# A graph layer and expert layers in one kernel: token lists made sixteen pairs at a time, with a reordered opening and four buffers in the last stage

## The diff under test

In the opening, POOL takes rstd ahead of dinv, DVE does the range work between the degree count and the row scales, the count has 30 steps in place of 32, and ACT makes three float32 rows of seven in place of four. The one-hot matrices of sixteen pairs are made by two DVE instructions, and ACT multiplies the token numbers into one of them. In the last stage there are four buffers for gathered rows and for sums in place of two, and the choices of the second tile of a step are added in two halves.

```diff
-NB = CPAD // OH
+NB = 2 * -(-CHUNKS // (2 * OH))
-Z_ACT = 4
+Z_ACT = 3
+CB = 4 * TOP
+BATCHES = -(-T * TOP // CB)
...
-        yk, x1r, acc, gs_s, hhs, hls = views(arena, [
-            ((2, TOP, D), F32), ((2, D), F32), ((2, D), F32), ((UNITS, SB), F32), ((UNITS, SB), F16), ((UNITS, SB), F16)])
+        yk = b2r.rearrange("p e d -> p (e d)").rearrange("p (a k d) -> p a k d", a=4, k=TOP)
+        x1r, acc, gs_s, hhs, hls = views(arena, [
+            ((2, D), F32), ((4, D), F32), ((UNITS, SB), F32), ((UNITS, SB), F16), ((UNITS, SB), F16)])
...
+            pool.wait_ge(s_ssq, T)
+            pool.tensor_scalar(veps[:, :], ssq[:, :], 1.0 / D, EPS, ALU.mult, ALU.add).then_inc(s_veps, 1)
+            pool.wait_ge(s_veps, 1)
+            pool.tensor_tensor(rstd[:, :], veps[:, :], mhalf[:, :], ALU.pow).then_inc(s_rstd, 1)
             pool.wait_ge(s_degs, 1)
             pool.tensor_tensor(dinv[:, :], deg[:, :], mhalf[:, :], ALU.pow).then_inc(s_dinv, 1)
-            pool.wait_ge(s_veps, 1)
-            pool.tensor_tensor(rstd[:, :], veps[:, :], mhalf[:, :], ALU.pow).then_inc(s_rstd, 1)
...
+            pool.iota(iota_r, [[1, P], [0, CB]], base=0, channel_multiplier=0, allow_small_or_imprecise_dtypes=True).then_inc(s_bc, 1)
...
-                        pool.wait_ge(s_yused, TOP * (t - 2) + k + 1)
+                        pool.wait_ge(s_yused, TOP * (t - 4) + k + 1)
...
-            def places(t, g, wait):
-                for k in range(TOP):
-                    if wait:
-                        dve.wait_ge(s_inv, t * TOP + k + 1 - TOP)
-                    nc.vector.tensor_scalar(oh_r[:, k, :], iota16[:, :], r_f[:, bass.ds(t, 1), k:k + 1].rearrange("p a k -> p (a k)"), None, ALU.is_equal)
-                    nc.vector.tensor_scalar(oh_b[:, k, :], iota_b, b_f[:, bass.ds(t, 1), k:k + 1].rearrange("p a k -> p (a k)"),
-                                            vcol[:, bass.ds(t - g * TG, 1)], ALU.is_equal, ALU.mult).then_inc(s_ohr, 1)
...
+            def places(i):
+                b, at, n = i % 2, i * CB, min(CB, T * TOP - i * CB)
+                if i >= 2:
+                    dve.wait_ge(s_inv, i - 1)
+                nc.vector.tensor_tensor(oh_r[:, b, :, 0:n], iota_r[:, :, 0:n], r_h[:, at:at + n].unsqueeze(1).to_broadcast([P, P, n]), ALU.is_equal).then_inc(s_ohr, 1)
+                nc.vector.tensor_tensor(oh_b[:, b, 0:n, :], iota_b.unsqueeze(1).to_broadcast([P, n, RB]),
+                                        b_h[:, at:at + n].unsqueeze(2).to_broadcast([P, n, RB]), ALU.is_equal).then_inc(s_ohb, 1)
...
-            def step_s(s, nq, next_nq, wait):
-                base(s - 1, 2, wait)
-                choices(s - 1, 0)
+            def step_s(s, par, nq, next_nq, wait):
+                base(s - 1, 1 - par, 2, wait)
+                choices(s - 1, 1 - par, 0, range(TOP))
                 hidden_s(s, range(0, KH), nq)
-                choices(s - 1, 1)
+                choices(s - 1, 1 - par, 1, range(0, TOP // 2))
                 hidden_s(s, range(KH, UNITS), nq)
                 low_s(s + 1, next_nq)
+                choices(s - 1, 1 - par, 1, range(TOP // 2, TOP))
...
+            for i in range(BATCHES):
+                act.wait_ge(s_ohr, i + 1)
+                if i >= 2:
+                    act.wait_ge(s_inv, i - 1)
+                for t in range(i * CB // TOP, min(T, (i + 1) * CB // TOP)):
+                    c = t * TOP % CB
+                    last = nc.scalar.activation(oh_v[:, i % 2, :, c:c + TOP], oh_r[:, i % 2, :, c:c + TOP], ACT.Copy, scale=vcol[:, t % TG:t % TG + 1])
+                last.then_inc(s_ohv, 1)
...
-                        pe.wait_ge(s_ohr, t * TOP + k + 1)
-                        nc.tensor.matmul(o, oh_r[:, k, :], oh_b[:, k, :], start=False, stop=False).then_inc(s_inv, 1)
+                pe.wait_ge(s_ohb, i + 1)
+                pe.wait_ge(s_ohv, i + 1)
+                for c in range(min(CB, T * TOP - i * CB)):
+                    mm = nc.tensor.matmul(o, oh_v[:, i % 2, :, c], oh_b[:, i % 2, c, :], start=False, stop=False)
+                mm.then_inc(s_inv, 1)
```

More of the change, by code:

```diff
@@ L48 @@
 MAX_FROM, SPLIT_FROM = 2, 29
-assert ROUTED_SB % 2 == 0 and SHARED == 2 and EXPERTS % 2 == 0 and T == 2 * SHARED_SB - 1 and SHARED_SB % 2 == 1 and KH * D == WL and SPLIT_FROM % 2 == 1 and MAX_FROM == 2 and SPLIT_FROM >= MAX_FROM + NE + 4 and SPLIT_FROM + NE + 2 == T
+assert ROUTED_SB % 2 == 0 and SHARED == 2 and EXPERTS % 2 == 0 and T == 2 * SHARED_SB - 1 and T % 4 == 1 and EXPERTS == 4 * TOP and SHARED_SB % 2 == 1 and KH * D == WL and SPLIT_FROM % 2 == 1 and MAX_FROM == 2 and SPLIT_FROM >= MAX_FROM + NE + 4 and SPLIT_FROM + NE + 2 == T
 assert GROUPS == 4 and 2 * RB <= 512
-assert PACK == 2 and CPAD >= CHUNKS + RING and CPAD % RING == 0 and NB % 2 == 0 and T == GRP * GRP
+assert PACK == 2 and CPAD >= CHUNKS + RING and CPAD % RING == 0 and NB * OH <= CPAD and T == GRP * GRP
 def gnn_ffn(nc, x, src_cols, dst_cols, dst_rows, w_t, b_cols, gamma_cols, beta_cols, gate_t, w1, b1_cols, w2, b2, out):
@@ L160, in gnn_ffn @@
         nb2 = sb("nb2", [P, 2], F32)
-        idx4 = sb("idx4", [P, 2, TOP], I32)
+        idx4 = sb("idx4", [P, 4, TOP], I32)
         idx2 = sb("idx2", [P, 2, 2], I32)
@@ L195, in gnn_ffn @@
         G = (T, EXPERTS)
-        (probs, hot, tmp_a, tmp_b, cum_a, cum_b, rank_s, mask16, rev16, top_v, vec_a, vec_b, r_f, b_f, tval,
-         oh_r, oh_b, iota_b, vcol, ebt, iota_sb) = views(big16, [
+        (probs, hot, tmp_a, tmp_b, cum_a, cum_b, rank_s, mask16, rev16, top_v, vec_a, vec_b, r_f, r_h, b_h,
+         oh_r, oh_v, oh_b, iota_r, iota_b, vcol, ebt, iota_sb) = views(big16, [
             (G, F32), ((TOP,) + G, F32), (G, F32), (G, F32), (G, F32), (G, F32), (G, F32), (G, F16), (G, F32), ((TOP, T), F32),
-            ((TOP, T), F32), ((TOP, T), F32), ((T, TOP), F32), ((T, TOP), F32), ((T,), F32),
-            ((TOP, P), F16), ((TOP, RB), F16), ((RB,), F16), ((TG,), F32), ((ROUTED_SB, EXPERTS), F32), ((ROUTED_SB,), F32)])
+            ((TOP, T), F32), ((TOP, T), F32), ((T, TOP), F32), ((T * TOP,), F16), ((T * TOP,), F16),
+            ((2, P, CB), F16), ((2, P, CB), F16), ((2, CB, RB), F16), ((P, CB), F16), ((RB,), F16), ((TG,), F32), ((ROUTED_SB, EXPERTS), F32), ((ROUTED_SB,), F32)])
         (tot_e, pre_e, pre_e2, blk_e) = views(arena[:, 10240:], [((EXPERTS,), F32), ((EXPERTS,), F32), ((EXPERTS,), F32), ((EXPERTS,), I32)])
@@ L264, in gnn_ffn @@
         s_ohr = sem("s_ohr")
+        s_ohb = sem("s_ohb")
+        s_ohv = sem("s_ohv")
         s_inv = sem("s_inv")
@@ L296, in gnn_ffn @@
         s_i4 = sem("s_i4")
-        s_yk0 = sem("s_yk0")
-        s_yk1 = sem("s_yk1")
+        s_yk = [sem(f"s_yk{j}") for j in range(4)]
         s_fl0 = sem("s_fl0")
@@ L301, in gnn_ffn @@
         s_yused = sem("s_yused")
-        s_ost0 = sem("s_ost0")
-        s_ost1 = sem("s_ost1")
+        s_ost = [sem(f"s_ost{j}") for j in range(4)]
         s_wraw, s_wst, s_xr, s_x1st, s_xnst = [s_wraw0, s_wraw1], [s_wst0, s_wst1], [s_xr0, s_xr1], [s_x1st0, s_x1st1], [s_xnst0, s_xnst1]
-        s_wl, s_bst, s_yk, s_fl, s_ost = [s_wl0, s_wl1], [s_bst0, s_bst1], [s_yk0, s_yk1], [s_fl0, s_fl1], [s_ost0, s_ost1]
+        s_wl, s_bst, s_fl = [s_wl0, s_wl1], [s_bst0, s_bst1], [s_fl0, s_fl1]
         s_dst = sem("s_dst")
@@ L445, in _, with store_out @@
                     sp.dma_start(wsb[:, j, :], wtab[bass.ds(2 * i + j, 1)].rearrange("e p n -> p (e n)")).then_inc(s_wl[j], 16)
-            def store_out(t, q):
+            def store_out(t, q, par):
                 sp.wait_ge(s_yused, TOP * t + TOP)
-                sp.dma_start(xt(out, t), acc[:, q, :]).then_inc(s_ost[q], 16)
+                sp.dma_start(xt(out, t), acc[:, 2 * par + q, :]).then_inc(s_ost[2 * par + q], 16)
             def refill(s, w, xs_nq, x1_nq):
@@ L460, in refill @@
                 for q in range(2):
-                    store_out(2 * s - 2 + q, q)
+                    store_out(2 * s - 2 + q, q, w)
             with sp.Fori(1, SHARED_SB // 2) as h:
@@ L467, in _ @@
             refill(SHARED_SB - 1, 1, 0, 1)
-            store_out(T - 1, 0)
-            for j in range(2):
-                sp.wait_ge(s_ost[j], 16 * ((T + 1 - j) // 2))
+            store_out(T - 1, 0, 0)
+            for j in range(4):
+                sp.wait_ge(s_ost[j], 16 * ((T + 3 - j) // 4))
         @block.gpsimd
@@ L586, in gather4 @@
                 if wait:
-                    pool.wait_ge(s_yk[j], 32 * (t - 2 - j) + 64)
+                    pool.wait_ge(s_yk[j], 16 * (t - j))
                     pool.sem_inc(s_go, 1)
@@ L594, in gather4 @@
                     if wait:
-                        pool.wait_ge(s_yused, TOP * (t - 2) + k + 1)
+                        pool.wait_ge(s_yused, TOP * (t - 4) + k + 1)
                         pool.sem_inc(s_go, 1)
                     pool.indirect_dma_start(yk[:, j, k, :], None, btab, bass.IndirectOffsetOnAxis(ap=idx4[:, j, k:k + 1], axis=0)).then_inc(s_yk[j], 16)
-            for t in range(2):
+            for t in range(4):
```

(71 more changed lines are left out.)

## What the kernel has to compute

```python
x = x + _L0_gnn_ref(_layernorm(x), edge_index, W, b, gamma, beta)   # 6250 nodes of 512; 106250 edges
x = x + _L0_ffn_ref(_layernorm(x), gate_w, re_*, se_*)              # 16 routed experts, 2 shared
...
# _L0_gnn_ref
deg = segment_sum(ones, col); dinv = rsqrt(deg)
out = segment_sum((dinv[row] * dinv[col])[:, None] * (x @ W.T)[row], col) + b
return gelu(batch_norm(out)) + identity
...
# _L0_ffn_ref
top_v, top_i = top_k(softmax(x @ gate_w.T), 4); top_v = softmax(top_v)
routed = sum over e of combine[:, e] * mlp_e(x)                     # only the 4 chosen of 16 count
shared = (mlp_0(x) + mlp_1(x)) / 2
return routed + shared
```

## Where the time went without the edit

| | PE | DVE | ACT | POOL | PE clock, of full | DMA share |
|---|---|---|---|---|---|---|
| profiled execution, 2793.09 us (span 2791.1), busy us | 2103.8 | 1646.6 | 889.6 | 1403.4 | | |
| 100 to 200 us (end of the opening) | 5.82 | 63.46 | 54.49 | 18.03 | 1.00 | 0.37 |
| 1620 to 1735 us (end of routing, token lists) | 73.75 | 109.38 | 0.00 | 0.00 | 0.50 | 0.00 |
| 1760 to 2430 us (routed stage) | 656.57 | 403.36 | 333.93 | 226.55 | 0.99 | 0.59 |
| 2460 to 2780 us (last stage, 23 steps) | 279.69 | 226.31 | 123.64 | 211.75 | 0.96 | 0.83 |

### Its profile

How to read it: one execution, slowest core, us unless ns; L and a number is a source line. 1 busy time by engine, 2 the same in 40 slices (tenths; PEclk the granted TensorE clock), 3 DMA queues, 4 the chain that set the end, 5 groups by cost and what they waited for, 6 DMA issues and landing times.

```text
span 2791.1 us, 56737 instructions
## 1 busy us (share of the span) xinstructions
PE 2103.8 (75%) x13430; PEld 1343.0 (48%) x13431; DVE 1646.6 (59%) x4033; ACT 889.6 (32%) x1823; POOL 1403.4 (50%) x1532
## 2 busy tenths in 40 slices
PE   7406677777766666776688537799999999988887
PEld 7403334333433333333566412576676676655564
DVE  8673544443335444452788798465666566556676
ACT  8360111111111011111676400345454444433343
POOL 1217777777777777774444200333333333256665
PEclk9998999988998888889555555899999999999999
DMA  6067888877777888884444500656656656578887
GB/s 219 0 246 224 274 262 266 278 252 220 228 215 257 293 284 293 286 276 154 147 158 162 215 0 16 245 183 196 195 189 199 195 184 195 182 236 268 264 281 232
DMA packets 232905, 590.86 MB, mean 212 GB/s; under 512 B 30640, under 2 KB 49968, under 8 KB 228144
## 3 DMA queue, kind: packets, MB, share of 16 engines
q0 software_dynamic: 99840, 327.24, 38.1%
q1 hardware_dynamic: 66816, 139.34, 14.1%
q10 hardware_dynamic: 66224, 124.01, 12.5%
HBM read 455.20 MB, written 135.27 MB: 212 GB/s over the span
## 4 chain that ended last, share of the span: by engine, by line
PE 37%; issue 19%; DVE 15%; DMA 12%; POOL 11%; DVEq 4%; ACT 2%; POOLq 1%; ACTq 0%; SPq 0%
PE bank L1489 11%; PE bank L1507 10%; DMA arena<-ytab,idx 9%; POOL arena L518 7%; PE bank L1352 6%; PE bank L1476 4%; DMA arena<-btab,idx 2%; DVE arena L1074 2%; PE bank L1379 2%; POOL arena L598 2%; POOL r L526 2%; PE bank L1324 2%; PE bank L1547 2%; DVE sel L750 1%; DVE st L841 1%
## 5 line engine op out<-in xcount | busy, mean ns | idle before, releaser
L518 POOL DMA_INDIRECT arena<-ytab,idx x832 | 810.7, 974 | 365.5 <-issue 204.0
L1352 PE MATMUL bank<-arena,sel 128*128 x1664 | 498.0, 437 | 220.8 <-SPq L390 196.6
L1489 PE MATMUL bank<-big 128*128 128x256 f16 (+1 forms) x3792 | 437.4, 273 | 14.1 <-issue 12.7
L1352 PEld LDWEIGHTS bank<-arena,sel 128*128 x1664 | 175.2, 105 | 532.3 <-issue 464.2
L1489 PEld LDWEIGHTS bank<-big 128*128 128x128 f16 x3792 | 369.6, 98 | 91.1 <-issue 20.6
L748 DVE COPY idx<-src_i x416 | 83.7, 201 | 514.2 <-PE bank L1352 429.9
L1507 PE MATMUL bank<-big 128*128 128x512 f16 x1296 | 297.4, 379 | 0.0
L569 POOL DMA_INDIRECT big<-xntab,idx x220 | 211.0, 959 | 124.4 <-POOL idx L565 89.0
L565 POOL COPY idx<-wraw 128x2 int32 (+1 forms) x110 | 20.1, 182 | 491.9 <-DVE big L999 333.2
L598 POOL DMA_INDIRECT arena<-btab,idx x196 | 202.7, 1034 | 114.3 <-DVE arena L1074 59.1
L1149 ACT ACTIVATE agg_ts<-bank 128x512 f32<-128x512 f32 x49 | 29.3, 597 | 698.5 <-PE bank L1372 698.5
(11 more groups left out here) (262 smaller groups left out, 2915.9 us busy)
## 6 DMA issues: line engine op xcount, KB each, us to landing
btab<-big ACTq DMA_DIRECT2D x108, 512.0 KB, 4.6
wraw<-in_w ACTq DMA_DIRECT2D x68, 512.0 KB, 7.1
wtab<-wspl ACTq DMA_DIRECT2D x18, 1024.0 KB, 6.0
big<-wtab SPq DMA_DIRECT2D x18, 1024.0 KB, 5.0
arena<-ytab,idx POOLq DMA_INDIRECT x832, 3.7
big<-in_x SPq DMA_DIRECT2D x7, 1792.0 KB, 18.6
ytab<-arena SPq DMA_DIRECT2D x49, 256.0 KB, 2.0
yself<-ytab ACTq DMA_DIRECT2D x49, 256.0 KB
```

Of the source, the lines that this page charges most:

```text
L518: pool.indirect_dma_start(rows[:, k, :], None, ytab, bass.IndirectOffsetOnAxis(ap=idx[:, k:k + 1], axis=0)).then_inc(s_gather[q], 16)
L1352: mm = nc.tensor.matmul(agg_b[par][:, :], weights(q), rows_flat[:, bass.ds(slot * (PACK * 2 * D) + (2 * q + part) * D, D)], start=(opens a ...
L1489: mm = nc.tensor.matmul(o, w1_parts[:, u, k, m * P:(m + 1) * P], x_hl[:, 0:nq, v, k, :], start=(k == 0 and u == 0 and v == 0), stop=(k == ...
```

## Measured

Run time went down by 2.7%.

The changed kernel took 2720.52 us (median of four runs, 2717.89 to 2721.81); the kernel before, beside it, 2793.9 us. The ratio is 0.9731, 95% interval [0.9712, 0.9751]. The profiled execution's span went from 2791.1 to 2720.0 us, 71.1 us less. The forecast was 2715 us, 2693 to 2742.

A forecast was written before the change was run, and what follows sets the result against it. The prediction took three stretches, opening, token lists and last stage, each to lie on the path that sets the end. Their gains, 29 + 22 + 27 = 78 us, gave a forecast of 2715 us, range 2693 to 2742.

The forecast's parts named there:

- The first two terms: Opening and token lists: forecast gains of 29 us and 22 us.
- the third: Last stage: forecast gain of 27 us, 24 us in the stage and 3 us at the end.
- Opening, 29 us forecast: Start to row stage: one POOL power off the path, DVE work hidden, two count steps and row passes saved, 29 us.
- The terms that the forecast names: Opening: power 8.2 us, range work about 5, integer reductions some 3, two count steps of some 2.9 each.
- Token lists, 22 us forecast: Token lists: 12.25 batches of 5 us and a fill give 64 us for 87.7; longer iota costs 2; gain 22.
- The rival: Token lists: batches pass DVE, ACT and PE serially, 11 us each, 135 us for 88, ending about 2811; slower, chance 0.02.
- the full rate: Token lists: second comparison of 3,648 elements takes 2.1 us, not 3.9, for a gain of 30 us; the less likely case.
- Last stage, 27 us forecast: Last stage: four buffers and split weighting remove most PE and POOL waits, 24 us, plus 3 at the end.
- this limit: Last stage: gain limited by DMA already 0.83 busy and PE's own work of 12.2 of 13.9 us per step.
- The 3 us at the end: End of the last stage: an earlier last gather was to gain 3 us.

## Afterwards

### Why the prediction was right, and the term that was too large

The kernel became 73 us faster because three stages became shorter, none by way of another: by the two traces the opening gave 28.5 us, the token lists 21 net and the last stage 18.7, and 2.9 us fell elsewhere. The forecast had 29, 22 and 27, 78 in all. The first two terms held; the third was too large by 8 us.

**Opening, 29 us forecast, 28.5 measured.** The forecast took one of POOL's two powers off the path, hid DVE's range work behind the other and behind PE's last counts, and dropped two count steps, so that DVE would start to scale rows at about 116 us. It started at 116.18, against 140.95. From the arrival of the degrees (104.71 before, 98.28 after) to that point 36.2 us became 17.9: 8.0 us by the power that is now done early, and 10.4 us by DVE work that now lies beside the other power (7.5) and the last counts (2.9). The two missing count steps, and a conversion of the edges' target numbers (dst) moved behind them, made the degrees 6.4 us earlier, and the row pass given from ACT to DVE shortened the row stage from 52.5 to 48.7 us. That the start came out to 0.2 us is in part luck. The terms that the forecast names, 8.2, 5, 3 and two steps of 2.9, add up to 22 us, which gives 119 us and not 116; the range work behind the power was worth 7.5 us in place of 5, and the degrees came 6.4 us earlier in place of 5.8. With the whole opening of before put back, the kernel took 2750.8 us, 30 us more: within the noise the gain reaches the end one for one.

**Token lists, 22 us forecast, 21 measured.** The forecast was a batch of about 5 us, set by DVE, with the second comparison at half the rate of the first. The batches came every 5.0 us with no wait on DVE: 1.2 us for 2,048 elements and 3.95 us for 3,648. The lists took 64.4 us in place of 87.7; the longer index pattern that POOL writes for them, 2.46 us, took back 2.4. The rival, that batches would pass DVE, ACT and PE one after the other at 11 us each, did not occur, since with two buffers ACT (2.56 us) and PE (3.26 us) work on one batch while DVE makes the next. That the repetition along the innermost axis sets the rate was shown by turning the layout around: the comparison fell to 2.05 us, but PE, reading its moving columns 32 bytes apart, took 0.42 in place of 0.20 us per product, the lists took 86.8 us and the kernel 2744.7. The layout of the change is the better of the two. Two figures of the forecast do not follow from its own terms: half the rate of the instruction that it names gives 4.1 us, not 3.9, and at the full rate batches of 3.3 us would have gained about 42 us, not 30. Neither changed the outcome.

The Trainium skill, "VectorE: DVE Perf Modes", in "What auto-detection actually checks", says that two 16-bit values per cycle need a step of plus or minus one in every tensor. The trace agrees, with 3.95 us where one operand stands still along the innermost axis and 2.05 us where none does.

**Last stage, 27 us forecast, 18.7 measured.** The forecast saw PE wait 39.4 us for DVE and POOL wait 59.1 us for free buffers, counted 24 us of that as won, without a working, and 3 more at the end. As the limit it took PE's own work, 12.2 us a step, and a DMA share of 0.83. The step that failed is this limit: POOL's own time is missing from it. What set the step was POOL. From 2403 to 2710 us its gathers (202.8 us), the gaps before them (91.4 us) and its copies of the indices (13.4 us) fill the whole 307 us, 13.0 us for each eight gathers; PE's own step is 11.3 us. POOL counts as busy for only 215.6 of these 307 us, so its share of the stretch alone did not show this.

Most of the 59.1 us was POOL's own time already. Behind a copy of indices POOL pauses about 0.98 us, and between two gathers 0.30 us, whichever engine the view names. Three rows of the kernel before show it:

```profile
2469.57 0.97 POOL L598 DMA_INDIRECT arena<-btab,idx  x1 [0.99 <-POOL idx L590]
...
2475.65 0.97 POOL L598 DMA_INDIRECT arena<-btab,idx  x1 [0.98 <-DVE arena L1074]
...
2490.94 0.97 POOL L598 DMA_INDIRECT arena<-btab,idx  x1 [3.70 <-DVE arena L1074]
```

Only the third is a wait for a buffer. Of the 46 pauses put down to DVE from 2460 to 2780 us, 13 were longer than those gaps, by 21.5 us in all, and that is what more buffers could win. The 3 us at the end did not come: from the start of the last gather to the end of the span it took 9.9 us before and 10.6 after.

In the changed kernel POOL was hardly held by full buffers. Of its 37 pauses put down to DVE (30.0 us), 25 stand behind a copy, and only one, of 2.08 us, is longer than the same gaps elsewhere. These two groups count gathers and sums of the changed kernel from 2380 to 2550 us:

```profile
L604 POOL DMA_INDIRECT big<-btab,idx x98 | 103.4, 1055 | 46.5 <-issue 21.3 <-POOL idx L596 15.1 <-DVE arena L1073 10.1
```

```profile
L1073 DVE SCALAR_TENSOR_TENSOR arena<-big,wraw,arena 128x512 f32<-128x512 f32 x91 | 68.5, 752 | 10.2 <-DVE arena L1073 5.2 <-DMA big<-btab,idx 2.8
```

POOL is 7 gathers ahead of the sums, where the buffers allow 16. One tile of POOL's work, early in the stage, in the timeline of POOL alone:

```profile
2399.34 0.19 POOL L596 COPY idx<-wraw 128x4 int32<-128x4 int32 x1
2400.35 0.97 POOL L604 DMA_INDIRECT big<-btab,idx  x1 [0.82 <-POOL idx L596]
2401.62 0.94 POOL L604 DMA_INDIRECT big<-btab,idx  x1 [0.30 <-issue]
2402.87 0.95 POOL L604 DMA_INDIRECT big<-btab,idx  x1 [0.30 <-issue]
2404.12 0.94 POOL L604 DMA_INDIRECT big<-btab,idx  x1 [0.30 <-issue]
2405.07 0.20 POOL L596 COPY idx<-wraw 128x4 int32<-128x4 int32 x1
```

Before each tile POOL copies four indices and waits for the copy, 1.0 us; later in the stage its instructions take longer, and a tile some 6.5 us. With the copies gone, eight of POOL's gathers take 11.2 us (256.8 us for 183 gathers), PE is busy for all of 257 us and the kernel takes 2681.7 us. With the copies kept and half of each row left out of the gathers, the DMA share falls to 0.63 and the kernel still takes 2723.7 us (both beside 2717.2 us for the kernel that they edit, which has the row loads moved ahead of the stores). Together these two runs show that POOL's issuing set the step, and not the DMA engines.

The order of the work only chose who waits. In the changed kernel PE waits 24.3 us for the next token rows, because their load stands behind a store that waits for the last sums. With the loads moved ahead of the stores that wait is gone, PE waits 23.0 us for DVE's halves, the low float16 parts that its second layer needs, and the kernel takes 2717.2 us. With the split of the choices undone it waits 27.3 us for the halves, and takes 2716.5 us. So of the change to the last stage the two extra buffers brought the gain; the split brought nothing that can be measured, since POOL has no time left. Whether the buffers for gathered rows or those for sums did it, no run tells apart.

The Trainium skill, "DMA: Bandwidth & Descriptors", in "SWDGE vs HWDGE vs iDMA", says that for DMAs from GpSimd its own cores compute the descriptors in software. The runs fit that: POOL was busy 1,076 ns for a gather of half rows, and 1,067 ns for one of whole rows in the changed kernel, so its time does not follow the bytes.

### What to carry to other kernels

When a fix removes the longest wait of a stage, add up, for every engine that takes part, its busy time and the fixed gaps between its instructions per step, the issuer of the DMAs above all; the second largest sum is the new step, however idle that engine looked. Before a pause counts as a wait, compare it with the same pause under another releaser: what both have is the engine's own time. If the wait moves from one engine to another with each reordering and the time stays, look for an engine that waits for nobody. A DMA share of 0.85 is no proof that the DMA engines are full: take away bytes and see whether the time moves.

### What the runs showed of the hardware that had not been expected

- PE's moving columns read 32 bytes apart cost twice as much: 0.42 against 0.20 us for 228 columns, both at the lower clock (granted 0.50, 1.2 GHz). The Trainium skill, "SBUF — State Buffer", in "Door 1: The DMA port swizzle", says that reads which go to a new 16-byte line each time pay a penalty. The run fits that, with a factor of two; no other distance was tried.
- The DMA engines went from a share of 0.85 and 279 GB/s to 0.95 and 324 GB/s in the same stage, once POOL issued faster.
- POOL's gathers took 0.95 us each at the start of the last stage and 1.07 on average over it, and 1.08 with half the bytes; what lengthens them was not tried.
